# Attention maxima: half of the products with the identity on ScalarE, and a new order of VectorE's small maxima

## What was changed

ScalarE makes the products of the second half of each chunk (`h = 1`) as eight activations with a scale of its own for each partition, in an order in which it makes the one-hot matrices of the next chunk behind them. VectorE makes those of the first half. VectorE's order in a chunk becomes: shift, block numbers into registers, reduction 0, product, small maximum 0, reduction 1, small maxima 1 to 3. `diag_made` becomes two semaphores, one for each half, and each small maximum waits for the one before it ahead of itself and not behind.

```diff
--- before.py
+++ after.py
@@ -1002,7 +1002,8 @@
         copied, passed, started, ident_made = (sem(f"m_{n}") for n in ("copied", "passed", "started", "ident_made"))
         landed, base = k.landed, k.landed_base
         stored = [sem(f"m_stored{q}") for q in range(Q)]
-        near, made, shifted, diag_made, spread_s, taken, kept = (sem(f"m_{n}") for n in ("near", "made", "shifted", "diag_made", "spread", "taken", "kept"))
+        near, made, shifted, spread_s, taken, kept = (sem(f"m_{n}") for n in ("near", "made", "shifted", "spread", "taken", "kept"))
+        diag_made = [sem(f"m_diag_made{h}") for h in range(PAIRS)]
         block = ctx.enter_context(nc.Block())
 
         @block.sync
@@ -1025,13 +1026,37 @@
         @block.scalar
         def _(act):
             nc.scalar.activation(ident_ps[:, 0:P], k.ident[:, :], ACT.Copy).then_inc(ident_made, 1)
-            with act.Fori(0, k.TURNS) as i:
+
+            def mark(i, q):
+
+                c = i * Q + q
+                act.wait_ge(spread_s, c * PAIRS + PAIRS)
+                one_hot_away(k, s, c, hot[q], near)
+                act.wait_ge(near, c + 1)
+                one_hot_of(k, hot[q]).then_inc(made, 1)
+
+            def spread(i, q):
+
+                c, h = i * Q + q, PAIRS - 1
+                act.wait_ge(shifted, c + (Q + 1))
+                act.wait_ge(spread_s, c * PAIRS + (Q - 1) * PAIRS)
+                for u in range(HALF):
+                    for head in range(HEADS):
+                        last = nc.scalar.activation(diag[q % 2 * PAIRS + h][:, u, head, :], k.ident[:, :], ACT.Copy,
+                                                    scale=moved[:, q % 2, h * HALF + u, head:head + 1])
+                last.then_inc(diag_made[h], 1)
+
+            def turn(i, last=False):
                 for q in range(Q):
-                    c = i * Q + q
-                    act.wait_ge(spread_s, c * PAIRS + PAIRS)
-                    one_hot_away(k, s, c, hot[q], near)
-                    act.wait_ge(near, c + 1)
-                    one_hot_of(k, hot[q]).then_inc(made, 1)
+                    spread(i, q)
+                    if not (last and q == Q - 1):
+                        mark(*((i, q + 1) if q < Q - 1 else (i + 1, 0)))
+
+            act.sem_inc(diag_made[1], 2)
+            mark(0, 0)
+            with act.Fori(0, k.TURNS - 1) as i:
+                turn(i)
+            turn(k.TURNS - 1, last=True)
 
         @block.tensor
         def _(pe):
@@ -1041,7 +1066,7 @@
                     c = i * Q + q
                     pe.wait_ge(made, c + 1)
                     for h in range(PAIRS):
-                        pe.wait_ge(diag_made, c * PAIRS + (h + 1))
+                        pe.wait_ge(diag_made[h], c + (h * 2 + 1))
                         pe.wait_ge(taken, c * PAIRS + (h + 1))
                         for u in range(HALF):
                             last = nc.tensor.matmul(spread_ps[h][:, u, :], hot[q][:, h * HALF + u, :],
@@ -1054,14 +1079,15 @@
             wide = [P, HALF * HEADS, P]
 
             def shift(i, q):
+                dve.wait_ge(diag_made[1], i * Q + (q + 1))
                 v.tensor_scalar(moved[:, q % 2, :, :], got[q][:, :, D:F], k.least[:, 0:1], None, ALU.add).then_inc(shifted, 1)
 
-            def spread(i, q, h):
+            def spread(i, q):
                 dve.wait_ge(shifted, i * Q + (Q + q + 1))
-                v.tensor_tensor(diag[q % 2 * PAIRS + h][:, :, :, :].rearrange("p u h e -> p (u h) e"),
+                v.tensor_tensor(diag[q % 2 * PAIRS][:, :, :, :].rearrange("p u h e -> p (u h) e"),
                                 ident_ps[:, 0:P].unsqueeze(1).to_broadcast(wide),
-                                moved[:, q % 2, h * HALF:(h + 1) * HALF, :].rearrange("p u h -> p (u h)").unsqueeze(2).to_broadcast(wide),
-                                ALU.mult).then_inc(diag_made, 1)
+                                moved[:, q % 2, 0:HALF, :].rearrange("p u h -> p (u h)").unsqueeze(2).to_broadcast(wide),
+                                ALU.mult).then_inc(diag_made[0], 1)
 
             def take(i, q, h):
                 c = i * Q + q
@@ -1069,39 +1095,44 @@
                 v.tensor_reduce(best[q % 2][:, h * HALF * HEADS:(h + 1) * HALF * HEADS],
                                 spread_ps[h][:, :, :].rearrange("p u (h e) -> p (u h) e", h=HEADS), AXX, ALU.max).then_inc(taken, 1)
 
-            def keep(i, q):
+            def keep(i, q, at, u):
 
                 c = i * Q + q
-                at = blocks_of(k, dve, s, c)
-                dve.wait_ge(taken, c * PAIRS + 2 * PAIRS)
-                for u in range(U):
-                    to = k.most[:, bass.ds(at[u], 1), :].rearrange("p a h -> p (a h)")
-                    v.tensor_tensor(to, to, best[q % 2][:, u * HEADS:(u + 1) * HEADS], ALU.max).then_inc(kept, 1)
-                    dve.wait_ge(kept, c * U + (u + 1))
+                to = k.most[:, bass.ds(at[u], 1), :].rearrange("p a h -> p (a h)")
+                dve.wait_ge(taken, c * PAIRS + (PAIRS + u // HALF + 1))
+                dve.wait_ge(kept, c * U + (u + 1))
+                v.tensor_tensor(to, to, best[q % 2][:, u * HEADS:(u + 1) * HEADS], ALU.max).then_inc(kept, 1)
+
+            def finish(i, q, between=None):
+
+                at = blocks_of(k, dve, s, i * Q + q)
+                take(i, q, 0)
+                if between:
+                    spread(*between)
+                keep(i, q, at, 0)
+                take(i, q, 1)
+                for u in range(1, U):
+                    keep(i, q, at, u)
 
             def turn(i, first=False):
 
                 for q in range(Q):
-                    before = (i, q - 1) if q >= 1 else (i - 1, Q - 1)
-                    some = q >= 1 or not first
                     dve.wait_ge(landed[q], i * (16 * U) + (base + 16 * U))
                     shift(i, q)
-                    for h in range(PAIRS):
-                        if some:
-                            take(*before, h)
-                        spread(i, q, h)
-                    if some:
-                        keep(*before)
+                    if q >= 1 or not first:
+                        finish(*((i, q - 1) if q >= 1 else (i - 1, Q - 1)), between=(i, q))
+                    else:
+                        spread(i, q)
 
             dve.sem_inc(taken, PAIRS)
             dve.sem_inc(shifted, Q)
+            dve.sem_inc(kept, 1)
             dve.wait_ge(ident_made, 1)
             turn(0, first=True)
             with dve.Fori(1, k.TURNS) as i:
                 turn(i)
-            for h in range(PAIRS):
-                take(k.TURNS - 1, Q - 1, h)
-            keep(k.TURNS - 1, Q - 1)
+            finish(k.TURNS - 1, Q - 1)
+            dve.wait_ge(kept, k.TURNS * Q * U + 1)
     k.landed_base += 1 * k.TURNS * 16 * U
 
 
```

## The computation

```python
a_src = jnp.einsum('hnf,f->hn', hp, w_src)
a_dst = jnp.einsum('hnf,f->hn', hp, w_dst)
e = a_src[:, src] + a_dst[:, dst] + fc_b[0]
e = jax.nn.leaky_relu(e, negative_slope=0.2)
seg_max = jax.ops.segment_max(e.T, src, num_segments=n)
e = jnp.exp(e - seg_max.T[:, src])
```

## Baseline

| | |
|---|---|
| time, median of 3 runs | 34881.37 us (34829.46 to 34895.42) |
| profiled execution | 34865.26 us |
| its span | 34863.5 us |
| VectorE (DVE) busy | 24012.1 us, 69% |
| TensorE (PE) busy | 24922.8 us, 71% |
| ScalarE (ACT) busy | 18377.7 us, 53% |
| GpSimd (POOL) busy | 19002.1 us, 55% |

### Its profile

The page is one execution under the profiler, slowest core; times in us unless marked ns, Lnnn a source line. Parts: engine busy times, 40 slices in busy tenths (PEclk is TensorE's granted clock), DMA queues, the critical chain, the costliest instruction groups (busy, mean ns, idle before and its releaser), DMA issues. The chain is left out here.

```text
span 34863.5 us, 506190 instructions
## 1 busy us (share of the span) xinstructions
PE 24922.8 (71%) x109314; PEld 18851.9 (54%) x109315; DVE 24012.1 (69%) x32356; ACT 18377.7 (53%) x67317; POOL 19002.1 (55%) x21358
## 2 busy tenths in 40 slices
PE   0000005776667877777779999999999998999999
PEld 0000002443226743333348878887887887887888
DVE  7500006777887645545559988888988888888888
ACT  0000003443335632322238878887887887887887
POOL 0777763665661035555545555555555555555555
PEclk9999996557998778888889999999999999999999
DMA  2111116773111035565558888888888888888888
GB/s 85 27 26 29 26 46 219 223 223 87 24 24 20 19 117 198 198 190 198 194 191 328 323 301 317 323 321 294 326 320 296 319 317 296 319 321 301 321 317 295
DMA packets 2649695, 7252.58 MB, mean 208 GB/s; under 512 B 1572986, under 2 KB 2063642, under 8 KB 2227516
## 3 DMA queue, kind: packets, MB, share of 16 engines
q1 hardware_dynamic: 1845260, 6330.76, 48.6%
q0 software_dynamic: 694720, 730.46, 9.3%
q10 hardware_dynamic: 109680, 190.99, 1.5%
HBM read 6103.15 MB, written 1147.36 MB: 208 GB/s over the span
## 5 line engine op out<-in xcount | busy, mean ns | idle before, releaser
L1726 POOL DMA_INDIRECT e_got<-round_table,e_index x9696 | 9204.7, 949 | 7032.1 <-ACT e_weight L1776 4138.7
L1897 DVE TENSOR_TENSOR e_weight<-e_weight,e_wide 128x2048 f32<-128x2048 f32 x7272 | 9722.6, 1395 | 168.5 <-DMA e_weight<-edge_weights 83.5
L1827 PE MATMUL e_node<-e_weight,e_hot 128*128 128x256 f32 x38784 | 9281.5, 391 | 715.6 <-issue 356.9
L1776 ACT ACTIVATE e_weight<-e_weight,e_got 128x32 f32<-128x32 f32 x38784 | 8501.9, 311 | 198.4 <-DMA e_weight<-edge_weights 110.7
L1827 PEld LDWEIGHTS e_node<-e_weight,e_hot 128*128 128x128 f32 x38784 | 7296.8, 194 | 1829.3 <-issue 817.0
L1827 PE MATMUL e_wide<-e_weight,e_hot 128*128 128x256 f32 x19392 | 4689.2, 385 | 326.5 <-DVE e_msg L1900 206.4
L1553 PE MATMUL g_weight_ps<-w,g_hidden 128*128 128x512 f32 x6464 | 3466.9, 679 | 1338.4 <-DVE g_weight L1594 1014.5
L752 POOL DMA_INDIRECT g_got<-second_table,g_index x3232 | 3070.9, 950 | 2213.3 <-DVE g_load L1601 1264.0
L1827 PEld LDWEIGHTS e_wide<-e_weight,e_hot 128*128 128x128 f32 x19392 | 3721.6, 193 | 939.1 <-issue 300.6
L1594 DVE TENSOR_TENSOR g_weight<-g_weight_ps,en_b 128x1024 f32<-128x1024 f32 x1616 | 1958.2, 1224 | 2315.2 <-remote 1172.9
L777 ACT ACTIVATE e_hot<-iota,neglo 128x128 f32<-128x128 f32 x9696 | 3096.9, 395 | 862.7 <-DMA s_attr<-edge_attr 829.7
(11 more groups left out here) (303 smaller groups left out, 32160.1 us busy)
## 6 DMA issues: line engine op xcount, KB each, us to landing
e_weight<-edge_weights SPq DMA_DIRECT2D x2424, 2048.0 KB
edge_weights<-g_weight SPq DMA_DIRECT2D x808, 1024.0 KB
e_got<-round_table,e_index POOLq DMA_INDIRECT x9696
edge_hidden<-h_hidden ACTq DMA_DIRECT2D x404, 256.0 KB
g_hidden<-edge_hidden SPq DMA_DIRECT2D x808, 128.0 KB
g_got<-second_table,g_index POOLq DMA_INDIRECT x3232
s_rows<-edge_attr SPq DMA_DIRECT2D x284, 176.0 KB
edges_by_src<-pad ACTq DMA_DIRECT2D x16, 2020.0 KB, 34.9
```

Of the source, the lines that this page charges most:

```text
L1726: g_.indirect_dma_start(got[q][:, u, :], None, k.round_table, bass.IndirectOffsetOnAxis(ap=index[q // 2][:, at:at + 1], axis=0)).then_inc( ...
L1776: half = a_.activation(w, w, ACT.Copy, scale=got[q][:, V - 1, f:f + 1])
L1827: last = t_.matmul(into, hot[q][:, u, :], weight[q][:, u, m * FOLD:(m + 1) * FOLD], start=m == 0, stop=m == 3)
L1897: v.tensor_tensor(w, w, x, ALU.mult).then_inc(done, 1)
```

## Expected

GpSimd was to bound the maxima stage at 5.2 us a chunk, 5.45 us with some irregular gaps; (6.14 - 5.45) x 404 = 280 us gained, giving 34,605 us, between 34,450 and 34,810.

## On the chip

New time over old: 1.0049, so close to no change.

The kernel became slower: 35022.75 us (median of 10 runs, 34993.61 to 35089.34) against 34860.89 us before (10 runs), a ratio of 1.0049 with a 95% interval of 1.0038 to 1.0060. The profiled execution took 35064.19 us, its span was 35062.4 us.

The account below looks back on a forecast made before the run.

Parts of the forecast that it names:

- 4.95 us a chunk: Maxima stage, VectorE: 5.78 - 1.13 - 0.2 = 4.45 us a chunk, plus 0.5 us of exposed block-number loads.
- GpSimd, at 5.2 us: Maxima stage: four gathers at 1.25 us each, 5.0 us, with index copy and waits about 5.2 us a chunk.
- the product taken away: Maxima stage, VectorE: one of two `m_diag` products leaves each chunk, 1.216 us, counted as about 1.13 us.
- the large operations' overlap: Maxima stage, VectorE: neighbouring operations overlap slightly, so removing a 1.216 us product saves about 1.13 us.
- ScalarE not being the bound: Maxima stage: with eight more operations, about 2.6 us, ScalarE has about 4.7 us a chunk, under GpSimd's 5.2.
- The loads of the block numbers: Maxima stage, VectorE: now right behind the short shift, some 0.4 us of work hides them; 0.5 us estimated exposed.
- the sum's last term: Maxima stage: part of the irregular gaps, 0.36 us a chunk, partly absorbed, takes GpSimd's 5.2 us to 5.45 us.
- the 5.45 us that was forecast: Maxima stage: forecast time a chunk in place of 6.14 us, over 404 chunks a gain of 280 us.
- a loss that the prediction named: Maxima stage: block-number loads exposed over 1 us, ScalarE's products late; 6.3 us a chunk, 34,950 us; chance of slower 0.06.

## Review

### Why the prediction was wrong

**The mechanism of the gain was right for an undisturbed chunk.** It was said that VectorE bounds the stage, that it would need 4.95 us a chunk after the change in place of 5.78, and that GpSimd, at 5.2 us, would then be the bound. The undisturbed chunk of the kernel after took 4.90 us. Three terms hold: the product taken away (1.216 us an operation before and after), the large operations' overlap, and ScalarE not being the bound (it stood idle 0.6 us in each undisturbed chunk). The loads of the block numbers left VectorE idle for 0.38 us, with 0.5 estimated. VectorE's busy time fell from 2158.6 to 1701.9 us. GpSimd never became the bound: over 2450 us of the stage VectorE waited 3.4 us for gathered rows ahead of its shifts.

**The step that failed is the sum's last term.** It took "some of the present irregular gaps (0.36 us a chunk, partly absorbed)", 0.25 us a chunk on top of GpSimd's 5.2: the gaps were taken to be a property of the stage that a faster VectorE would partly absorb. They grew; the stage took 6.45 us a chunk, 1.25 above the 5.2. Undisturbed time fell by 351 us (from 5.77 to 4.90 us, 403 times); the time above it rose from 147 to 625 us, that is by 478 us. The difference is the 127 us by which the stage got longer. The 0.36 us were misread in another way too: half of them, 0.19 us, are regular, the longer last interval of every turn of four (5.97 us a chunk on average in a turn without a stall).

**Main cause of the outcome: stalls, in which VectorE's register instructions take 0.7 us and begin 1.4 us apart in place of 0.04 us, and which the shorter chunk brings on.** VectorE's slow instructions in the stage rose from 52 to 537. In the kernel after, the 122 intervals that hold one last 8.75 us on average, the other 281 last 5.45 us; before, there were 15 of the first kind (9.02 us) and 388 of the second (6.03 us). So away from the stalls a chunk took the 5.45 us that was forecast. That it is the very number is chance: half of those intervals last 5.0 us or less, and the mean holds longer ones that a stall leaves behind it. ScalarE loses time in the same stretches, waiting up to 8.9 us at line 783 for a semaphore that it raises itself. A smaller part of the loss reaches VectorE through TensorE: 134.4 us of waiting ahead of the reductions, 1.7 before. This is near the way to a loss that the prediction named, ScalarE's products reaching TensorE late and holding up the second reduction, though most of the waiting lies ahead of the first; how much of it follows from stalls wasn't separated.

That the shorter chunk is enough was shown by shortening it without the change: with VectorE's second product cut to a quarter, and nothing added anywhere, there were 324 slow instructions and the kernel was 0.17% slower than before (0.05 to 0.29). With ScalarE's half of the change alone there were 344 and it was 0.19% slower; with the new order of the small maxima alone 77, and no difference that can be measured (1.0005, 0.9994 to 1.0015). The whole change lost 0.49%. Making ScalarE's half with 13 instructions a chunk fewer, which also leaves ScalarE less work, brought that to 0.21%, and left 475 slow instructions.

**GpSimd's part.** Unbroken gathers aren't needed for the stalls: with VectorE padded by 0.6 us GpSimd paused after nearly every four gathers again, and 336 slow instructions stayed (1.0018). GpSimd slowed by two small copies a chunk, with no run longer than four, brought the kernel back to the time before (0.9996, 0.9984 to 1.0008) with 677 slow instructions; why that variant loses less time to more slow instructions was not settled. But they belong to the picture: from the ninth gather of an unbroken run on (starts no more than 1.5 us apart), 22% of VectorE's register, branch and semaphore instructions were slow in the kernel after, and 5.8% otherwise; with the short product 21% and 2.1%.

**The number of instructions was not shown to be the cause.** 24 instructions a chunk that only wait, added to the nearly idle SyncE of the unchanged kernel, made it 0.79% slower, and 24 increments in their place 0.96%. SyncE's own instructions became slow, its stores late, and GpSimd waited 739.5 and 735.3 us for them. VectorE had 357 slow instructions with the waits, 334 of them in long unbroken runs of gathers, and 101 with the increments. The strongest evidence against such a limit lies in a stage that the change doesn't touch. From 1000 to 1500 us of the kernel before, where the edges are sorted and GpSimd scatters rows by one indirect DMA every 1.27 us, the whole core issues 2.9 instructions a us, and 252 of VectorE's 337 register, branch and semaphore instructions take 0.6 to 0.8 us.

**What stays open.** What makes an instruction slow, and why the shorter chunk makes more of them. GpSimd's indirect DMAs are the one condition that was nearly always there. In the whole kernel before, 376 of the 23,824 register operations of VectorE (branches and semaphores left out) that have the start of an indirect DMA less than 3 us away were slow, and none of the other 7,128; in the kernel after, 946 of 24,586 and none of 7,266; in no other run over 3 of those others. The attention layer right behind this stage, with 25 instructions a us and no gather, has none among 6,819. Indirect DMAs aren't enough by themselves: the last layer, with 9,696 gathers, has none among VectorE's 10,464 either. No run took the gathers away from this stage, so that part is argued. Fetching of the instructions isn't it as far as the DMA records show: one packet carried instructions from 8250 to 10700 us before, three after. The slow durations may also come from the records that a trace is made of. The Trainium skill, "NOTIFIC — the notification-queue block", section "Overflow: three behaviours, one of which stalls the engine", says that the block which takes in the engines' records holds its producers back when its internal pipeline is full. The page gives no duration for that, and no run here separates the two. The time is lost in the timed runs as well: the profiled execution of the kernel after took 35064.19 us, within the 34993.61 to 35089.34 us of its timed ones. But each timed run has a recorded span too, so none is known to have run without records.

### What to carry to other kernels

A gain worked out from an undisturbed chunk holds only if the mean is near it: take the distribution of the intervals, not one interval, and ask what the long ones are, before shortening the rest. Idle time that ends in "issue" or "remote", on engines whose waits should be over, points to the sequencers: list their register instructions, and compare their durations with the usual 0.04 us. Do so above all where GpSimd issues indirect DMAs, and look at a stage that the change doesn't touch before a theory is built on the one that it does. Even instructions on an idle engine aren't free where that engine issues a store that somebody waits for.

### What the runs showed of the hardware

- Register and branch instructions of VectorE and SyncE have two durations here, 0.04 to 0.06 us and 0.7 us. In a stall they begin up to 1.4 us apart; of the 116 stalls of the kernel after (slow instructions under 3 us apart), four in five lasted 3 to 8 us. No register or branch instruction of ScalarE, TensorE or GpSimd in this stage was slow in any of the ten kernels.
- The long durations stand beside indirect DMAs: 946 of the 24,586 register operations of VectorE with the start of one less than 3 us away, none of 7,266 others (kernel after). In the sorting stage, with one every 1.27 us and 2.9 instructions a us on the whole core, three in four of VectorE's were slow.
- Semaphore updates are late in a stall: the one that line 783 waits for was recorded at 9500.34 us and at 9520.68 us, 4.2 and 4.5 us after the ScalarE operation that makes it had ended (9496.17 and 9516.15 us).
- A gather of 128 rows holds GpSimd for 0.95 us, and in an unbroken run the next starts 1.25 us after it.
- 24 wait instructions a chunk on SyncE, 0.06 us apart when undisturbed, cost 0.7 us a chunk (6.86 against 6.14 us).
- TensorE's granted clock in the stage was 0.97 and 0.96 of full speed in the two kernels with few stalls (the one before and the new order alone) and 0.88 to 0.92 in the others, also where TensorE's work was the same. The records hold two levels, half and full speed; its matmuls took 635 ns on average before and 691 after.
